# First attention: another order of work on TensorE, VectorE and ScalarE, gates as tangents; last attention: rebuilt around four score matmuls at once, with root steps on GpSimd

### What is the reference?

```python
# attention of layer 0 (COPE): q from layernorm(x), k and v from ctx
gates = jax.nn.sigmoid(attn_logits)
pos = jnp.flip(jnp.cumsum(jnp.flip(gates, axis=-1), axis=-1), axis=-1)
pos = jnp.minimum(pos, npos_max - 1)
logits_int = jnp.einsum('bhqd,dn->bhqn', query, pos_emb)
...
return logits_ceil * w + logits_floor * (1.0 - w)
# scores = softmax(logits + cope(Q, logits, pos_emb)); out = scores @ V @ Wo + bias; x = x + out
...
# attention of layer 3: q and k are normalised within each head
def layernorm(x, g, b):
    mu = jnp.mean(x, axis=-1, keepdims=True)
    var = jnp.mean(jnp.square(x - mu), axis=-1, keepdims=True)
    return (x - mu) * jax.lax.rsqrt(var + EPS) * g + b
q = layernorm(q, ln_g, ln_b) * SCALE
k = layernorm(k, ln_g, ln_b)
attn = jax.nn.softmax(jnp.einsum('bhqd,bhkd->bhqk', q, k), axis=-1)
```

### What does the change do?

Layer 0: the gates are tanh of half the score; the missing constant comes in as a matmul of ones with the triangle in bfloat16, one of 512 columns for each quad. TensorE adds slopes and straight scores ahead of turning the base terms, and the projections of a tile are made at the end of the `body` before. ScalarE empties q and k (`leave_heads`) ahead of the exponentials of the tile before, not behind them. VectorE makes the slope terms ahead of the base terms, and normalises tokens behind the maxima. Layer 3: all four quads of scores are computed together; the mean of a head is taken out of the weights in the setup; the inverse root is a bit-pattern seed on VectorE and three rounds of four multiplications or additions on GpSimd; gain and bias are applied as the heads leave PSUM, and GpSimd spreads the keys over the four head positions. A second copy of the context tile is loaded for the values. The diff, cut (new waits of `leave_heads`, the load and lines that were only taken away in layer 3's `body` are left out):

```diff
-CHANGE, TERMS, SLOPED = 13, 14, 15
+SLOPED, CHANGE, TERMS = 13, 14, 15
...
+        if l == 3:
+            if follows(0, k):
+                sp.wait_ge(qkT_mm, k)
+            sp.dma_start(ctxv[:], ctx_t[bass.ds(k, 1), :, :].rearrange("b d s -> d (b s)")).then_inc(ctxv_in, 16)
...
+    def roots(k):
+        def step(n, ins):
+            ins.then_inc(root_step, 1)
+            pool.wait_ge(root_step, ROOT_STEPS * k + n)
+        pool.wait_ge(qk_step, QK_STEPS * (k + 1))
+        y, h, t = (qk_t[:, i, :] for i in (1, 2, 3))
+        for i in range(3):
+            step(4 * i + 1, pool.tensor_tensor(t, y, y, ALU.mult))
+            step(4 * i + 2, pool.tensor_tensor(t, t, h, ALU.mult))
+            step(4 * i + 3, pool.tensor_tensor(t, t, threehalves[:], ALU.add))
+            step(4 * i + 4, pool.tensor_tensor(y, y, t, ALU.mult))
+    def expand_keys(k):
+        pool.wait_ge(kl_ready, k + 1)
+        pool.wait_ge(s_mm[QUADS - 1], n0 + k)
+        pool.tensor_tensor(k4, kl[:].unsqueeze(1).broadcast_to([128, QH, S]),
+                           smask[:, l, :].unsqueeze(2).broadcast_to([128, QH, S]), ALU.mult).then_inc(k4_ready, 1)
...
+        roots(0)
+        expand_keys(0)
+        roots(1)
         spread_v(0)
-        with pool.Fori(0, B - 1) as k:
-            bias_x(k)
+        expand_keys(1)
+        bias_x(0)
+        with pool.Fori(0, B - 2) as k:
+            roots(k + 2)
             spread_v(k + 1)
+            expand_keys(k + 2)
+            bias_x(k + 1)
...
+            nc.tensor.matmul(pbank[r], onesb[:], trib16[:].unsqueeze(1).broadcast_to([128, QH, S]),
+                             start=True, stop=False)
             for j in range(QH):
-                m = nc.tensor.matmul(pbank[r][:, j * S:(j + 1) * S], gateT[:, QH * r + j, :], tri2[:],
-                                     start=True, stop=True)
+                m = nc.tensor.matmul(pbank[r][:, j * S:(j + 1) * S], gateT[:, QH * r + j, :], tri,
+                                     start=False, stop=(j == QH - 1))
...
-        turned_scores(0, 0)
         positions(0)
-        def body(k, p, first=False, more=True):
+        prepare(1)
+        def body(k, p, first=False, more=2):
             if not first:
-                turn_terms(k - 1)
                 add_slopes(k - 1)
                 scores_again(k - 1, 1 - p)
+                turn_terms(k - 1)
                 add_base(k - 1)
-            if more:
-                prepare(k + 1)
-            if not first:
                 for r in range(QUADS):
                     turn(k - 1, r)
             if more:
...
                 positions(k + 1)
             if not first:
                 project(k - 1)
+            if more > 1:
+                prepare(k + 2)
         body(0, 0, first=True)
-        with pe.Fori(0, (B - 2) // 2) as pair:
+        with pe.Fori(0, (B - 4) // 2) as pair:
             body(2 * pair + 1, 1)
             body(2 * pair + 2, 0)
-        body(B - 1, 1, more=False)
-        body(B, 0, more=False)
+        body(B - 3, 1)
+        body(B - 2, 0, more=1)
+        body(B - 1, 1, more=0)
+        body(B, 0, more=0)
...
+        def plain_scores(k):
+            pe.wait_ge(q_ready, n0 + k + 1)
+            pe.wait_ge(k4_ready, n0 + k + 1)
             for r in range(QUADS):
+                pe.wait_ge(exp_done[r], n0 + k)
+            for r in range(QUADS):
+                q = slice(32 * r, 32 * r + 32)
+                nc.tensor.matmul(pbank[r], qT[q, :], k4[q, :, :].rearrange("p j s -> p (j s)"),
+                                 start=True, stop=True).then_inc(s_mm[r], 1)
+        def turn_tokens6(k):
+            pe.wait_ge(xn_ready, n0 + k + 1)
+            if follows(0, k, 2):
+                pe.wait_ge(kl_ready, k - 1)
+                pe.wait_ge(vst_ready, n0 + k - 1)
+            nc.tensor.transpose(p_xT, xb[:], ident).then_inc(xT_mm, 1)
+        def token_heads(k):
+            pe.wait_ge(xT_copied, n0 + k + 1)
+            pe.wait_ge(ctx_in, 16 * (n0 + k + 1))
+            nc.tensor.matmul(p_qk7[:, 0:128], xbT[:], wq(l, 0), start=True, stop=True)
+            nc.tensor.matmul(p_qk7[:, 128:256], ctxb[:], wq(l, 1), start=True, stop=True).then_inc(qkv_mm, 1)
+        def turn_heads(k, more=True):
+            pe.wait_ge(qk_scaled, k + 1)
+            pe.wait_ge(ctxv_in, 16 * (k + 1))
+            if more:
+                pe.wait_ge(xT_copied, n0 + k + 2)
+            nc.tensor.transpose(p_q, qk_n[:, 0:128], ident)
+            nc.tensor.transpose(p_k, qk_n[:, 128:256], ident)
+            nc.tensor.matmul(p_v, ctxv[:], wq(l, 2), start=True, stop=True).then_inc(qkT_mm, 1)
+        turn_tokens6(0)
+        token_heads(0)
+        pe.wait_ge(xT_copied, n0 + 1)
+        turn_tokens6(1)
+        turn_heads(0)
+        token_heads(1)
+        def body(k, left=5, first=False):
+            if left > 1:
+                plain_scores(k + 1)
+            if left > 3:
+                turn_tokens6(k + 3)
+            if not first:
+                pe.wait_ge(qk_step, QK_STEPS * ((min(k + 3, B) if isinstance(k, int) else k + 3) - 1) + 1)
+                outputs(k)
+                denominators(k)
+            if left > 1:
+                turn(k + 1, 0)
+            if left > 2:
+                turn_heads(k + 2, left > 3)
+            if left > 1:
+                turn(k + 1, 1)
+            if not first:
+                project7(k)
+            if left > 3:
+                token_heads(k + 3)
+            if left > 1:
+                turn(k + 1, 2)
+                turn(k + 1, 3)
+        body(-1, first=True)
+        with pe.Fori(0, B - 4) as k:
             body(k)
+        for k in range(B - 4, B):
+            body(k, left=B - k)
...
+    def leave_both(k):
+        act.wait_ge(qkT_mm, k + 1)
+        act.wait_ge(s_mm[QUADS - 1], n0 + k)
+        nc.scalar.activation(qT, p_q, ACT.Identity, bias=lngb[:, 1:2], scale=lngb[:, 0:1]).then_inc(q_ready, 1)
+        if follows(0, k):
+            act.wait_ge(k4_ready, n0 + k)
+        nc.scalar.activation(kl[:], p_k, ACT.Identity, bias=lngb[:, 1:2], scale=lngb[:, 0:1]).then_inc(kl_ready, 1)
...
-                                 ACT.Sigmoid).then_inc(sig_done, 1)
+                                 ACT.Tanh, scale=0.5).then_inc(sig_done, 1)
...
+                leave_heads(k + 1, 1 - p)
+                leave_values(k + 1, 1 - p)
             if not first:
                 probabilities(k - 1)
             if more:
-                ahead(k + 1, 1 - p)
+                gates(k + 1)
+                slopes(k + 1, 1 - p)
+                keep_positions(k + 1, 1 - p)
+            if more > 1:
+                leave_tokens(k + 2)
...
+        def body(k, left=5):
+            if left > 3:
+                leave_tokens(k + 3)
             if left > 1:
+                for r in range(QUADS - 1):
+                    exponentiate(k + 1, r)
+            if left > 2:
+                leave_both(k + 2)
+            if left > 1:
+                exponentiate(k + 1, QUADS - 1)
+                copy_turned(k + 1, 2)
+            if left > 2:
                 leave_values(k + 2)
+            if left > 1:
+                copy_turned(k + 1, 3)
...
+    def slope_terms(k, p):
+        at(k, SHIFTS[BITS - 1])
+        if follows(l, k):
+            dve.wait_ge(dp_used, k)
+        V.scalar_tensor_tensor(dp, pos[p], 2.0 * (NPOS - 1), xr[p], ALU.min, ALU.mult).then_inc(front, 1)
...
-        if l in MASKED:
-            V.tensor_reduce(nmax[:, hs], quad, AX, ALU.max, negate=True).then_inc(nmax_ready[r], 1)
-            return
-        V.tensor_reduce(mx[:, hs], quad, AX, ALU.max).then_inc(max_ready[r], 1)
-        dve.wait_ge(max_ready[r], k + 1)
-        V.tensor_scalar(nmax[:, hs], mx[:, hs], -1.0, None, ALU.mult).then_inc(nmax_ready[r], 1)
+        V.tensor_reduce(nmax[:, hs], quad, AX, ALU.max, negate=True).then_inc(nmax_ready[r], 1)
...
-        dve.wait_ge(qk_mm, k + 1)
-        raw = by8(pbank[6][:, 128:384])
-        step(1, V.tensor_reduce(qk_t[:, 0, :], raw, AX, ALU.add))
-        step(2, V.scalar_tensor_tensor(by8(qk_c[:]), over(qk_t[:, 0, :], HD), -1.0 / HD, raw, ALU.mult, ALU.add))
-        step(3, V.tensor_tensor(qk_s[:], qk_c[:], qk_c[:], ALU.mult))
-        step(4, V.tensor_reduce(qk_t[:, 0, :], by8(qk_s[:]), AX, ALU.add))
-        step(QK_VAR, V.tensor_scalar(qk_t[:, 1, :], qk_t[:, 0, :], 1.0 / HD, EPS, ALU.mult, ALU.add))
-        dve.wait_ge(qk_rooted, k + 1)
-        step(6, V.reciprocal(qk_t[:, 3, :], qk_t[:, 2, :]))
-        step(7, V.tensor_tensor(by8(qk_s[:]), by8(qk_c[:]), over(qk_t[:, 3, :], HD), ALU.mult))
-        step(8, V.tensor_tensor(qk_c[:], qk_s[:], lngb[:, 0, :], ALU.mult))
+        dve.wait_ge(qkv_mm, n0 + k + 1)
+        step(1, V.tensor_copy(qk_c[:], p_qk7))
+        step(2, V.tensor_tensor(qk_s[:], qk_c[:], qk_c[:], ALU.mult))
+        step(3, V.tensor_reduce(qk_t[:, 0, :], by8(qk_s[:]), AX, ALU.add))
+        step(4, V.tensor_scalar(qk_t[:, 0, :], qk_t[:, 0, :], HD * EPS, None, ALU.add))
```

(127 more changed lines are left out.)

111 lines of the change are left out of this document (42 added, 69 removed).

### What did one profiled run look like?

How to read it: one execution, slowest core, us unless ns; L and a number is a source line. 1 busy time by engine, 2 the same in 40 slices (tenths; PEclk the granted TensorE clock), 3 DMA queues, 4 the chain that set the end, 5 groups by cost and what they waited for, 6 DMA issues and landing times.

```text
span 3290.8 us, 67548 instructions
## 1 busy us (share of the span) xinstructions
PE 2732.3 (83%) x22988; PEld 2042.3 (62%) x22988; DVE 2160.2 (66%) x4154; ACT 1732.5 (53%) x4285; POOL 199.2 (6%) x395
## 2 busy tenths in 40 slices
PE   2778778787787758997999979998577888699998
PEld 1555556555555545666999966664244455599997
DVE  5888888888888867885111138887666666633333
ACT  2555555655556416774434437771277777344443
POOL 0000000000000001112000001110000000100000
PEclk9777878788787769997999999998799888699999
DMA  2000000000000000000000000000000000000001
GB/s 82 2 2 2 2 2 2 2 2 2 2 2 2 1 0 8 9 9 14 14 7 13 6 2 8 9 8 0 3 5 5 5 5 4 7 10 10 12 10 29
DMA packets 36851, 26.11 MB, mean 8 GB/s; under 512 B 7744, under 2 KB 32832, under 8 KB 36672
## 3 DMA queue, kind: packets, MB, share of 16 engines
q1 hardware_dynamic: 36800, 25.45, 2.6%
HBM read 23.34 MB, written 2.10 MB: 8 GB/s over the span
## 4 chain that ended last, share of the span: by engine, by line
PE 62%; ACT 15%; DVE 14%; issue 7%; DVEq 1%; SPq 1%; DMA 0%; ACTq 0%
PE pb L858 14%; PE pb L847 11%; ACT attention_space L984 9%; PE pb L598 6%; PE pb L588 4%; PE pb L567 3%; PE pb L620 3%; PE pb L611 3%; PE pb L532 2%; PE pb L636 2%; DVE attention_space L1317 2%; DVE attention_space L1314 2%; DVE nmax L1328 2%; PE pb L542 2%; PE pb L579 2%
## 5 line engine op out<-in xcount | busy, mean ns | idle before, releaser
L984 ACT ACTIVATE attention_space<-pb,nmax 128x128 f32<-128x128 f32 x2048 | 570.6, 402 | 194.9 <-DVE nmax L1336 124.0
L1667 DVE SCALAR_TENSOR_TENSOR X<-pb,expert_space,X 128x128 f32<-128x128 f32 x768 | 216.5, 344 | 585.5 <-PE pb L858 584.8
L1176 ACT ACTIVATE expert_space<-pb,expert_space 128x512 f32<-128x512 f32 x512 | 323.8, 686 | 469.1 <-PE pb L847 446.3
L858 PEld LDWEIGHTS pb<-expert_space 128*128 128x128 f32 x4096 | 484.6, 192 | 32.5 <-DVE X L1667 18.6
L858 PE MATMUL pb<-expert_space 128*128 128x128 f32 x4096 | 486.0, 276 | 18.3 <-ACT expert_space L1176 18.2
L598 PE MATMUL pb<-cst,attention_space 128*128 128x128 f32 x2048 | 393.4, 326 | 110.8 <-ACT attention_space L984 106.7
L1280 DVE COPY_PREDICATED attention_space<-attention_space 128x1552 f32<-128x1552 uint8 (+2 forms) x192 | 441.0, 2297 | 8.3 <-DVE attention_space L1271 2.6
L598 PEld LDWEIGHTS pb<-cst,attention_space 128*128 128x128 f32 x2048 | 264.2, 163 | 246.9 <-ACT attention_space L984 168.6
L847 PE MATMUL pb<-XTs,w1s 128*128 128x512 f32 x1536 | 396.8, 403 | 1.0 <-POOL w1s L444 1.0
L847 PEld LDWEIGHTS pb<-XTs,w1s 128*128 128x128 f32 x1536 | 278.2, 190 | 52.9 <-issue 1.9
L992 ACT COPY attention_space<-pb 128x512 f32<-128x512 f32 x352 | 209.0, 594 | 67.5 <-PE pb L598 64.8
(11 more groups left out here) (216 smaller groups left out, 3995.6 us busy)
## 6 DMA issues: line engine op xcount, KB each, us to landing
ctxb<-ctx_t SPq DMA_DIRECT2D x128, 64.0 KB, 1.7
expert_space<-f_w SPq DMA_DIRECT2D x16, 256.0 KB, 2.7
expert_space<-f_w SPq DMA_DIRECT2D x32, 128.0 KB, 2.1
out<-X SPq DMA_DIRECT2D x1, 2048.0 KB, 8.7
wat<-attn_w SPq DMA_DIRECT2D x1, 1024.0 KB
attention_space<-iota_in SPq DMA_DIRECT2D x1, 516.0 KB
wf<-f_w SPq DMA_DIRECT2D x1, 512.0 KB
hide<-mask_b SPq DMA_DIRECT2D x1, 512.0 KB
```

Of the source, the lines that this page charges most:

```text
L858: m = nc.tensor.matmul(pbank[4 + g % Y_BANKS][:, t * D:(t + 1) * D], hT[g % 2][:, c, t * S:(t + 1) * S], w2b[p][:, c * 128:(c + 1) * 128], ...
L984: e = nc.scalar.activation(prob[:, h, :], src, ACT.Exp, bias=nmax[:, h:h + 1])
L1176: nc.scalar.activation(hT[g % 2][:, c, :], pbank[(g * nch + c) % H_BANKS][:, :], ACT.Gelu, bias=b1b[p][:, c:c + 1]).then_inc(e_gelu, 1)
L1667: a = V.scalar_tensor_tensor(X[:, b, :], pbank[4 + g % Y_BANKS][:, t * D:(t + 1) * D], WGT[:, bass.ds(2 * pair + (b * n + p), 1)], X[:, b, ...
```

### How long did it take before?

| what | value |
|---|---|
| median of 3 runs | 3291.43 us |
| the profiled execution | 3292.57 us, its span 3290.8 us |
| busy, whole span | PE 83%, DVE 66%, ACT 53%, POOL 6% |
| 534.47 to 568.56 us, one tile of layer 0 | PE busy 27.08, DVE 29.69, ACT 19.66 of 34.09 us |
| 2100 to 2200 us, layer 2's attention | PE busy 96.15, DVE 84.62, ACT 74.81 of 100 us, PE clock 1.00 |
| 2600 to 2700 us, layer 3's attention | PE busy 86.46, DVE 69.35, ACT 74.67 of 100 us, PE clock 0.87 |

### What happened to the run time?

Change in run time: -6.3%.

The changed kernel takes 3085.02 us (median of 4 runs, 3083.31 to 3085.73) against 3291.89 us (median of 4 runs of the kernel before); the ratio is 0.9372, 95% interval 0.9356 to 0.9389.

The account below looks back on a forecast made before the run. Layer 0 was taken as a chain through VectorE and TensorE with VectorE's work as floor, layer 3 as masked form plus head steps and GpSimd's chain: 3291 - 31 - 118 + 3 = 3145 us, 8 in 10 between 3075 and 3210.

Parts of the forecast that it names:

- Layer 3, forecast 9.9 us a tile, 118 us: Layer 3: a tile falls from 13.69 to 9.9 us, 3.8 us saved on each of 31 tiles, 118 us.
- the head steps: Layer 3, VectorE: six short steps and the scaling, added to the masked form's 7.75 us tile, about 2.2 us.
- work that leaves: Layer 3, VectorE: keys and tokens no longer handled there, 1.0 us a tile taken off; hiding matmuls fall away too.
- The term for GpSimd: Layer 3: GpSimd's operations total 6.5 us, roots have about 4 us before the scaling; tile taken as 9.9, not 9 us.
- Layer 0, forecast 33.1 us a tile, 31 us: Layer 0: a tile falls from 34.09 to 33.1 us, 1.0 us on each of 31 tiles, 31 us.
- the heads' standstill: Layer 0: TensorE stands still 2.8 us a tile while ScalarE empties the heads; the new order takes that off the path.
- VectorE's waits: Layer 0: VectorE's waits for maxima and denominators nearly close; it works 29.69 of 34.09 us a tile.
- The returning costs: Layer 0, TensorE: projections at the body's end, about 1.7 us, and four extra matmuls, about 1 us, nearly eat the 2.8.
- The counting matmuls: Layer 0, TensorE: four matmuls that come with the change add about 1 us a tile.
- VectorE's own work is the floor of layer 0: Layer 0: VectorE's own work bounds the tile from below; it works 29.69 us of a 34.09 us tile.
- The clock, forecast to give back 1 to 2 us: Layer 0: granted clock is 0.50 around TensorE's gap; with fewer gaps it should be back earlier, for 1 to 2 us.
- The table loads, forecast off the path: Layer 0, ScalarE: the two saved table loads lie off the path.

### Why was the prediction right, and where it missed?

The main cause of the measured 207 us is the rebuilt attention of layer 3, in which all four quads of scores are computed, then their maxima, then the exponentials: the profile has 155 us in that layer (13.45 us a tile became 8.92, and the pipeline fills 14.7 us sooner). With the square root and its two table loads put back on ScalarE in the rebuilt layer the kernel took 3090.8 us against 3085.0, so it is the rebuilt layer and not the root's move to GpSimd. How the 155 us divide between the order of the work and the shorter head steps on VectorE (mean taken out of the weights, gain and bias applied by ScalarE) no run separated. The other 52 us are layer 0's, and what carries them is ScalarE emptying the heads ahead of the exponentials: with that alone undone the kernel took 3188.4 us, 103 more.

**Direction and total.** The forecast was 3145 us (3075 to 3210); 3085.0 came, inside the range, with a gain 61 us larger than the likeliest case. Of these, 37 us lie in layer 3, 21 in layer 0 and 3 ahead of it. The setup was put at 3 us more; the first normalised tokens of layer 0 did come 2.1 us later (51.46 us instead of 49.35), but its first division came 0.5 us earlier (116.5 us instead of 117.0).

**Layer 3, forecast 9.9 us a tile, 118 us.** The forecast took the masked layers' 7.75 us a tile, added the head steps and took off work that leaves, about 9 us, and then added about 0.9 us for GpSimd's chain. The mechanism was right, and the step that missed is the base. It is 8.17 us, seen with two rounds of root steps in place of three, and not 9. The forecast added 1.2 us of VectorE's work to the whole tile of the masked layers, although TensorE was the nearly full engine there (96.15 of 100 us) and VectorE had room (84.62). VectorE's own work, with the forecast's 2.2 us added and 1.0 us taken off, gives the better sum: 0.8462 x 7.75 + 2.2 - 1.0 = 7.8 us, and 7.96 us of work (0.9749 x 8.17) were measured. The term for GpSimd held: 9.05 us a tile in the steady part are 0.88 us above that base, and VectorE stands 1.04 us a tile waiting for the root steps; taking one round away won 27 us.

In GpSimd's own sum, one chained root step was put at 0.3 us (0.33 measured) and the wide spreading of keys at 1.5 us (1.04 measured). The sum was given as 6.5 us, but its terms as stated, 12 x 0.3 + 1.5 + 2 x 0.45, give 6.0; about 6.0 us (3.84 + 1.04 + 0.62 + 0.46) were measured. One term was missing from the sum of the whole: filling layer 3's pipeline took 42.8 us and takes 28.1.

**Layer 0, forecast 33.1 us a tile, 31 us.** 32.3 came, 52 us. That the heads' standstill would go held. That VectorE's waits would nearly close came half true: they were 4.4 us a tile (34.09 less 29.69) and are 2.5 (23.68 us in 307). The returning costs were named rightly and priced too low in their effect. The projections at the end of TensorE's body take 1.74 us there (508.95 to 510.69 us); put back under the maxima, with tokens normalised and emptied to match, they gave 1.7 us a tile and 47 us in all. The counting matmuls were put at 1 us a tile; tables and positions together did grow from 5.55 us (526.15 to 531.70) to 6.4 us (502.59 to 509.00), 0.85 us a tile, yet taking the tangents away gave 1.71 us a tile and 51 us. That the total still beat the forecast is due to the other side of the sum: undoing the early emptying of the heads cost 3.3 us a tile, more than the 2.8 us of standstill.

That VectorE's own work is the floor of layer 0 was nearly reached and not shown: with sigmoid gates, and again with the projections under the maxima, a tile took 30.7 us, with 29.8 us of VectorE's work in it. Either removal alone reaches 30.7 us, so their gains are not expected to add; a kernel with both was not run.

**The clock, forecast to give back 1 to 2 us.** It does come back earlier: 13.65 us of each tile are at the 1.2 GHz level before, 10.24 and 6.83 in turn after. How much of layer 0's gain is the clock and how much the vanished gap was not separated by any run. The rest of the difference follows the low level as well: the high level lasts 23.9 us a tile in the changed kernel, with sigmoid gates and with the projections under the maxima. With either of these two alterations the low level is 6.8 us in each tile, and 23.9 + 6.8 = 30.7 us. In the changed kernel 30.7 and 34.1 us alternate, 32.4 us on average. So the 1.7 us a tile lie wholly in the low stretch; whether the longer chain draws the clock down or both follow from the waits is not shown.

**The table loads, forecast off the path.** With sigmoid gates two loads of 1.28 us a tile are back and the kernel is faster, and its tile is as long (30.72 us) as that of the kernel with tangents, no loads and the projections under the maxima (30.71), so they cost nothing that shows. The Trainium skill, page ScalarE: Activation LUTs, section Table sets: the hidden batching unit, says that tanh shares a set with exp, while sigmoid stands in another; the trace agrees, with no load between tangents and exponentials after the change and two loads a tile with sigmoid. The same page of the Trainium skill, section What ACT_TABLE_LOAD costs, gives about 1283 ns for the load and about 1380 ns of drain, 2.66 us for a switch. The loads here are 1.28 us; no drain shows beside them (with sigmoid gates the load at 513.17 us is followed by the gates at 514.47, and the one at 501.76 starts 0.02 us after the copy ahead of it ends), so here the measurement decides, with 1.3 us.

**The slope terms moved ahead.** The prediction gave them no price of their own, and rightly: with their order undone the kernel took 3088.8 us, within 4 us.

### What carries over to other kernels?

Before an instruction is saved on one engine, ask what the replacement costs on the engine that sets the pace: the tangents save two table loads in ScalarE's idle time and pay with matmuls on TensorE's chain, 51 us in all. Work that hides in an unavoidable wait (projections under the maxima) should stay there when a loop is reordered: moving it out cost 47 us. When work is added to a loop, add it to the busy time of the engine that gets it and not to the length of the tile: an engine with idle time takes part of it for nothing. And when two engines are within a few per cent of each other, removing either of two costs may reach the same floor: price each removal against the floor, not by adding.

### What did the runs show of the hardware?

- The granted clock went along with a small change in TensorE's chain: 0.85 us of extra matmul work a tile went with 1.71 us of tile time. The high level lasted 23.9 us a tile with and without it; the low level lasted 6.8 us in each tile without it, and 6.8 and 10.2 us in turn with it.
- GpSimd and VectorE side by side: VectorE's product of 128x256 took 0.42 us alone (2607.47 us in the kernel before). In the changed kernel it took 0.63 us when GpSimd's 128x128 operation had started 0.12 us ahead of it, and that one took its usual 0.46 us. When VectorE's 128x256 product started first, by 0.11 us, it took 0.42 us and GpSimd's 128x128 took 0.62. With the square root back on ScalarE, GpSimd's 128x512 spreading started first and took 1.04 us, VectorE's product took 0.94 us (2453.12 to 2454.06 us), and GpSimd's next 128x128 took 0.64. So in each pair the later one was the longer one. That they hold each other up is argued from the overlap; no run separated it.
- GpSimd's chained operations on 128x32 took 0.24 to 0.25 us, with 0.33 us from start to start. Twelve are 3.8 us. They kept the kernel 6 us ahead of the square root on ScalarE, and still stood in VectorE's loop: four of them fewer took 27 us off the kernel.
